# A two-layer graph network: first stage in another order, head scores with 128 rows and fp32r edges

### Which function is being tuned?

```python
# x: (64, 128, 256) f32, adj: (64, 128, 128) int32; H = 8 heads of 32, L = 3 layers
def heads(x, A, W_proj, W_att, b_att):
    xh = (x @ W_proj).reshape(B, N, H, 32).transpose(0, 2, 1, 3)
    s = a_src[..., :, None] + a_dst[..., None, :] + b_att        # a_src, a_dst = xh @ W_att halves
    s = where(A > 0, leaky_relu(s, 0.2), -1e30)
    return relu(softmax(s) @ xh)                                   # heads side by side: (B, N, 256)

def layers(x, A):
    mask = A + eye > 0
    for l in range(3):
        s = where(mask, leaky_relu(x @ w_src[l] + (x @ w_dst[l]).T + b[l], 0.2), -inf)
        h = layernorm(x + softmax(s) @ x, g1[l], beta1[l])
        x = layernorm(h + gelu(h @ W1[l] + b1[l]) @ W2[l] + b2[l], g2[l], beta2[l])
    return x

x = layernorm(x + heads(x, adj, ...))
x = layernorm(x + layers(x, adj))
```

### What does the change do?

The edge mask `edge0` is fp32r instead of bf16, and the head scores use an fp32r identity for it. The selecting matrix and the row tiles have 128 rows instead of 40 and 36; the added ones are zero. `sd_waste` has four rows that are used in turn. In the first stage the turning and projection of the next group come two to three heads earlier in the slot on PE and ACT, the scores of its heads 0 and 1 move from the start of the next slot to the end of this one, and the products of `weights_bias` are issued one `f` at a time between a head's turning and its sum (where a slot has no heads, ahead of the loop), each with its own increment.

```diff
--- before.py
+++ after.py
@@ -126,8 +126,9 @@
         prep_col = sb("prep_col", [P, 1])
         ident = sb("ident", [P, P])
         ident_b = sb("ident_b", [P, P], BF16)
+        ident_r = sb("ident_r", [P, P], F32R)
         off_diag = sb("off_diag", [P, P], BF16)
-        KR = 32 + H
+        KR = P
         sel = sb("sel", [KR, H], F32R)
         half_neg = sb("half_neg", [P, G])
 
@@ -135,7 +136,7 @@
         xin = sb("xin", [P, RX, G, D])
         xs = sb("xs", [P, RS, G, D])
         adj_in = sb("adj_in", [P, G, N], I32)
-        edge0 = sb("edge0", [P, RE0, G, N], BF16)
+        edge0 = sb("edge0", [P, RE0, G, N], F32R)
         edge1 = sb("edge1", [P, RE1, G, N], BF16)
         nT_hi, nT_lo = (sb(f"nT_{p}", [P, KD, NG], F32R) for p in ("hi", "lo"))
         gelu = sb("gelu", [P, RG, NG])
@@ -157,8 +158,8 @@
 
 
         sd = sb("sd", [P, 2, 2 * G])
-        sd_waste = sb("sd_waste", [P, 2 * G, D], BF16)
-        rows1 = sb("rows1", [32 + G, P], F32R)
+        sd_waste = sb("sd_waste", [P, 4, D], BF16)
+        rows1 = sb("rows1", [KR, P], F32R)
         w1 = sb("w1", [P, NG])
         pT = sb("pT", [P, NG])
         neg_max1 = sb("neg_max1", [P, G])
@@ -387,7 +388,7 @@
                 pool.wait_ge(s_edge0, k + 1)
                 if k >= RE1:
                     pool.wait_ge(s_z, rank[k - RE1, L - 1] + 1)
-                pool.tensor_tensor(edge1[:, k % RE1, :, :], edge0[:, k % RE0, :, :],
+                pool.tensor_tensor(edge1[:, k % RE1, :, :], f32(edge0[:, k % RE0, :, :]),
                                    spread(off_diag[:, :].rearrange("p (o n) -> p o n", o=1), [P, G, N]),
                                    ALU.mult).then_inc(s_edge1, 1)
 
@@ -598,6 +599,9 @@
                 for f in range(FT):
                     if k is not None:
                         head_exp(k, f // 2, f)
+                    if xk < TEAM and f == 5:
+                        head_rows(xk)
+                    if k is not None:
                         if f % 2 and f < FT - 1:
                             head_leaky(k, f + 1)
                             head_leaky(k, f + 2)
@@ -609,12 +613,13 @@
                         for part in range(KD):
                             nT_part(*after, part)
                     if xk < TEAM:
-                        if f in (3, 4):
-                            xT_part(xk, f - 3)
-                        if f >= 4:
-                            xh_part(xk, f - 4)
-                        if f == 5:
-                            head_rows(xk)
+
+                        if f == 1:
+                            xT_part(xk, 0)
+                        if f == 3:
+                            xT_part(xk, 1)
+                        if 3 <= f < 7:
+                            xh_part(xk, f - 3)
                     if f == 5 and later:
                         exponential(*later)
                 if after:
@@ -695,15 +700,14 @@
             nr = NB + 2 * NK
             pe.transpose(T[:, 0:nr], rows_in, ident[0:nr, 0:nr]).then_inc(s_cols_ps, 1)
 
-            def weights_bias(b):
+            def weights_bias(b, f):
                 l, k = blocks[b]
-                pe.wait_ge(s_cols, 1)
-                pe.wait_ge(s_stage[b % RS], 16 * (b // RS + 1))
+                if f == 0:
+                    pe.wait_ge(s_cols, 1)
+                    pe.wait_ge(s_stage[b % RS], 16 * (b // RS + 1))
                 c = NB + NK + l * KD + k
-                for f in range(FT):
-                    mm = pe.matmul(U1[:, k * NB + l * FT + f:k * NB + l * FT + f + 1],
-                                   stage(b)[:, f * P:(f + 1) * P], cols[:, c:c + 1], start=True, stop=True)
-                mm.then_inc(s_bmm, 1)
+                pe.matmul(U1[:, k * NB + l * FT + f:k * NB + l * FT + f + 1],
+                          stage(b)[:, f * P:(f + 1) * P], cols[:, c:c + 1], start=True, stop=True).then_inc(s_bmm, 1)
 
             def turn_x(k, part, turned):
 
@@ -744,7 +748,7 @@
                     pe.wait_ge(s_xb_free, 3 * k + 3)
                     pe.wait_ge(s_edge0, k + 1)
                 bank_ = score_bank(k, h)
-                pe.matmul(bank_[:, :], ident_b[:, :], edge0[:, k % RE0, :, :].rearrange("p g n -> p (g n)"),
+                pe.matmul(bank_[:, :], ident_r[:, :], edge0[:, k % RE0, :, :].rearrange("p g n -> p (g n)"),
                           start=True, stop=False)
                 pe.matmul(bank_[:, :], spread(sel[:, h:h + 1], [KR, P]), rows0[:, :], start=False, stop=True)\
                   .then_inc(s_hz, 1)
@@ -784,10 +788,9 @@
                 pe.wait_ge(s_edge1, k + 1)
                 pe.matmul(T[:, :], ident_b[:, :], edge1[:, k % RE1, :, :].rearrange("p g n -> p (g n)"),
                           start=True, stop=False)
-                K = 32 + G
                 for g in range(G):
                     c = slice(g * P, (g + 1) * P)
-                    mm = pe.matmul(T[:, c], spread(sel[0:K, g:g + 1], [K, P]), rows1[:, :],
+                    mm = pe.matmul(T[:, c], spread(sel[:, g:g + 1], [KR, P]), rows1[:, :],
                                    start=False, stop=g == G - 1)
                 mm.then_inc(s_z, 1)
 
@@ -849,18 +852,31 @@
 
             def first_slot(j):
                 k, xk, after, later = early_of(j, 1), either(j, 0, 0), unit(j + 1), unit(j + 2)
+                if k is None:
+                    for b in weight_blocks(j):
+                        for f in range(FT):
+                            weights_bias(b, f)
                 for f in range(FT):
                     if k is not None:
                         if f == 0:
-                            for h in range(4):
-                                wait(pe, s_hw, k * H + h - 1)
+                            for h in (2, 3):
+                                pe.wait_ge(s_hw, k * H + h - 1)
                                 head_scores(k, h)
+                            if j == -2:
+                                pe.wait_ge(s_bias, 1)
                         turn_head(k, f, 0)
+                        for b in weight_blocks(j):
+                            weights_bias(b, f)
                         head_sum(k, f // 2, EARLY[f // 2], f % 2, (k + 1) * G)
+                        if xk < TEAM and f == 1:
+                            turn_x(xk, 0, 0)
                         if f in (1, 3):
                             for h in (f + 3, f + 4):
-                                wait(pe, s_hw, k * H + h - 1)
+                                pe.wait_ge(s_hw, k * H + h - 1)
                                 head_scores(k, h)
+                    elif f == 1:
+                        pe.wait_ge(s_wp_ready, 1)
+                        turn_x(xk, 0, 0)
                     if f == 0 and after:
                         pe.wait_ge(s_xb_free, 3 * TEAM)
                         aggregate(*after)
@@ -871,17 +887,19 @@
                     if after and f >= 5:
                         if f == 5:
                             pe.wait_ge(s_src, TEAM * G)
-                            pe.wait_ge(s_bias, 1)
                         up(*after, f - 5)
                     if xk < TEAM:
-                        if f in (3, 4):
-                            if xk == 0 and f == 3:
-                                pe.wait_ge(s_wp_ready, 1)
-                            turn_x(xk, f - 3, 0)
-                        if f >= 4:
-                            project(xk, f - 4, 0)
-                        if f == 5:
+                        if f == 2:
+                            turn_x(xk, 1, 0)
+                        if 2 <= f < 6:
+                            project(xk, f - 2, 0)
+                        if f == 4:
                             dst_rows(xk)
+                        if f == 7:
+
+                            for h in (0, 1):
+                                wait(pe, s_hw, xk * H + h - 1)
+                                head_scores(xk, h)
                     elif f == 7:
                         for part in range(2):
                             turn_x(xk, part, TEAM * H)
@@ -898,8 +916,6 @@
                         if after:
                             pe.wait_ge(s_nT_lo, rank[after] * KD + KD)
                         turn_probs(*later)
-                for b in weight_blocks(j):
-                    weights_bias(b)
 
             def slot(j):
                 now, after, later = unit(j), unit(j + 1), unit(j + 2)
@@ -986,6 +1002,7 @@
             for first in (0, 32):
                 some = slice(first, first + H)
                 prep(dve.tensor_copy(sel[some, :], ident[some, some]))
+            dve.tensor_copy(ident_r[:, :], ident[:, :])
             dve.tensor_copy(ident_b[:, :], ident[:, :]).then_inc(s_wp_ready, 1)
             dve.wait_ge(s_cols_ps, 1)
             dve.tensor_copy(cols[:, :], T[:, 0:NB + 2 * NK]).then_inc(s_cols, 1)
@@ -1011,7 +1028,7 @@
             def weights_lo(b):
                 l, k = blocks[b]
                 dve.wait_ge(s_hi_done, b + 1)
-                dve.wait_ge(s_bmm, b + 1)
```

(8 more changed lines are left out.)

### What does the profiler show before the change?

How to read it: one execution, slowest core, us unless ns; L and a number is a source line. 1 busy time by engine, 2 the same in 40 slices (tenths; PEclk the granted TensorE clock), 3 DMA queues, 4 the chain that set the end, 5 groups by cost and what they waited for, 6 DMA issues and landing times.

```text
span 2041.6 us, 26937 instructions
## 1 busy us (share of the span) xinstructions
PE 1885.4 (92%) x8883; PEld 1500.9 (74%) x8961; DVE 1253.4 (61%) x3744; ACT 1031.9 (51%) x2542; POOL 830.0 (41%) x1003
## 2 busy tenths in 40 slices
PE   5777769999999999999999999999999999999996
PEld 3545447777777778777778777777777778888885
DVE  4234355556565777666574867566565877676666
ACT  3243335565565565565565565564565564344431
POOL 4101121344353543444353543443453534455454
PEclk7555559999999999999999999999999999999998
DMA  5000000000000000000000000100000000000001
GB/s 204 30 27 16 16 0 1 0 17 1 6 1 1 16 22 26 25 13 1 6 1 1 16 22 27 37 1 1 6 1 1 11 11 16 6 1 1 0 1 42
DMA packets 31017, 32.28 MB, mean 16 GB/s; under 512 B 1288, under 2 KB 29216, under 8 KB 30880
## 3 DMA queue, kind: packets, MB, share of 16 engines
q1 hardware_dynamic: 29328, 27.27, 4.0%
q10 hardware_dynamic: 1424, 3.28, 0.4%
q0 software_dynamic: 128, 0.02, 0.0%
HBM read 22.17 MB, written 8.39 MB: 15 GB/s over the span
## 4 chain that ended last, share of the span: by engine, by line
PE 71%; ACT 18%; issue 5%; DVE 4%; DMA 1%; POOL 0%; ACTq 0%; POOLq 0%; DVEq 0%
PE bank L846 24%; ACT w L547 7%; PE bank L773 7%; PE bank L689 7%; PE bank L691 6%; PE bank L690 6%; PE bank L810 4%; PE bank L761 3%; PE bank L749 2%; PE bank L730 2%; ACT w L573 2%; ACT L573 2%; PE bank L819 2%; ACT L590 2%; PE bank L737 1%
## 5 line engine op out<-in xcount | busy, mean ns | idle before, releaser
L846 PE MATMUL bank<-w,gelu 128*128 128x256 f32 x3072 | 736.6, 383 | 1.2 <-DVE xs L1141 1.0
L846 PEld LDWEIGHTS bank<-w,gelu 128*128 128x128 f32 x3072 | 565.1, 190 | 103.2 <-issue 30.2
L590 ACT ACTIVATE gelu<-bank,bias 128x512 f32<-128x512 f32 x384 | 266.1, 693 | 555.8 <-PE bank L691 555.1
L689 PE MATMUL bank<-nT_hi,w_hi 128*128 128x512 f32 x768 | 364.7, 475 | 13.2 <-ACT gelu L590 11.8
L691 PE MATMUL bank<-nT_hi,w_lo 128*128 128x512 f32 x768 | 303.6, 395 | 0.0
L690 PE MATMUL bank<-nT_lo,w_hi 128*128 128x512 f32 x768 | 303.5, 395 | 0.0
L404 POOL TENSOR_TENSOR xin<-xin,heads_out 128x256 f32<-128x256 f32 (+1 forms) x52 | 45.6, 876 | 533.0 <-DVE heads_out L1059 533.0
L396 POOL TENSOR_TENSOR rstd_n<-vareps_n,half_neg 128x4 f32<-128x4 f32 x96 | 97.4, 1014 | 341.9 <-DVE vareps_n L1072 341.9
L773 PEld LDWEIGHTS bank<-xh,hT 128*128 128x128 f32 x1024 | 153.9, 224 | 77.0 <-DVE hT L1049 42.3
L547 ACT ACTIVATE w<-w,top,edged 128x128 f32<-128x128 f32 x512 | 204.0, 485 | 0.0
L773 PE MATMUL bank<-xh,hT 128*128 128x34 f32 x1024 | 158.0, 305 | 44.8 <-DVE hT L1049 29.6
(11 more groups left out here) (115 smaller groups left out, 2556.8 us busy)
## 6 DMA issues: line engine op xcount, KB each, us to landing
xin<-in_x_dram SPq DMA_DIRECT2D x16, 512.0 KB, 4.4
out_dram<-xs SPq DMA_DIRECT2D x16, 512.0 KB, 2.8
adj_in<-in_adj_dram SPq DMA_DIRECT2D x16, 256.0 KB, 2.9
xs<-in_L_gnn_W_dram SPq DMA_DIRECT2D x6, 512.0 KB, 10.3
w<-in_L_gnn_W_dram SPq DMA_DIRECT2D x3, 1024.0 KB, 8.6
attw<-in_L_gnn_attn_w_dram ACTq DMA_DIRECT2D x1, 768.0 KB, 9.4
gamma<-in_L_gnn_g_dram ACTq DMA_DIRECT2D x2, 384.0 KB, 12.4
shift<-in_L_gnn_beta_dram ACTq DMA_DIRECT2D x2, 384.0 KB, 13.1
```

What stands on the lines that cost most here:

```text
L590: act.activation(gelu[:, e % RG, :], up_bank[f % 2][:, :], ACT.Gelu, bias=bias1[:, l * FT + f:l * FT + f + 1]).then_inc(s_g, 1)
L689: pe.matmul(dst, a_hi, b_hi, start=first, stop=False)
L846: mm = pe.matmul(half(down_bank[g], g), gelu[:, e % RG, c], w2[:, l, f, :], start=f == 0 and g % 2 == 0, stop=f == FT - 1 and g % 2 == 1)
```

### How fast was the old version?

| what | value |
|---|---|
| time, median of three | 2040.41 us (2039.27 to 2042.3) |
| profiled execution: its time, its span | 2043.31 us, 2041.6 us |
| PE busy | 1885.4 us (92%) |
| PEld, DVE, ACT, POOL busy | 1500.9, 1253.4, 1031.9, 830.0 us |
| PE in 40 slices, tenths | 5777769999999999999999999999999999999996 |
| PEclk in 40 slices, tenths | 7555559999999999999999999999999999999998 |

### What was expected?

Until about 305 us a chain PE, ACT, DVE, PE at half clock bounds the kernel, from about 315 us a nearly full PE. About 40 us (order), 18 (dense scores) and 5 (early heads) make about 63: 1975 us, range 1938 to 2004.

### Did it help?

The edit saved 3.8% of the run time.

The changed kernel takes 1960.44 us (median of 4, 1958.34 to 1969.48) against 2039.94 us for the kernel before on the same chip: ratio 0.9617, 95% interval 0.9586 to 0.9648. It is faster by 79.5 us. The forecast was 1975 us with a range from 1938 to 2004 us.

What follows compares the result with a forecast made beforehand.

Steps and rivals of the forecast that it cites:

- the order's 40 us: First stage: 2 x 6.6 for beta products, 3 x 8 for the projection, 3 for scores put ahead; about 40 us.
- The dense stage: From about 315 us: scores in fp32r with 128 rows take 0.48 instead of 0.75 us a head; at most 26, counted 18.
- The early heads' scores: First stage: the 32 early heads' shorter score products add some 5 us.
- The beta products: First stage, two slots: 32 products ending a slot, 6.63 us on the chain, move into PE's waits for the hT copy.
- The projection's place: First stage, three slots: turning and projection two to three heads earlier let ACT run ahead; 2 us a head, 8 a slot.
- The scores of heads 0 and 1 put ahead: First stage: they shorten the restart by about 2 us a slot; 3 us in the sum.
- The clock: First stage: busier PE and full rows may bring back full clock in part; not sized, widens the range downwards.
- The fear of a lower clock in the dense stage: Dense stage: full-row fp32r products lower the granted clock, say to 0.94, giving 2080 us; chance of slower 0.03.

### Why was the prediction right, and where its sum was not?

The direction and the time were right: 1975 us forecast, 1960.44 us measured. The main cause of the 79.5 us is in two nearly equal parts that act in different stages. The new order of the first stage alone brought the kernel to 1999.85 us, 40.1 us less, and nothing of it in the dense stage. The full rows with fp32r edges in the old order brought it to 1998.72 us, 41.2 us less: 29.8 us in the dense stage and 14.3 us in the first. (The stages are parted at the fourth of the 48 divisions by the attention sums that each kernel has; such parts are read from the profiled executions, here 3 us further apart than the medians.) Of that pair the rows do all: the changed kernel with bf16 edges again took 1958.27 us, with 40 and 36 rows again 2009.13 us.

In the sum, the order's 40 us agree with the 40.1 us measured alone by luck, as none of its three terms came out as sized. In the changed kernel the first stage saved 55.2 us, where 45 were counted (40 for the order, 5 for the scores of the early heads), and the dense stage 29.8 us, where 18 were.

**The dense stage was sized too small, and for a reason that is half wrong.** The forecast put down the slow score products to changes of type or of rows, and counted 18 us, with a discount because the types still change at the self-edge scores. The type is not what costs: with bf16 edges and 128 rows the dense stage gained 31.4 us, with fp32r edges and 40 rows it lost 2.0; fp32r edges cost 1.6 us in it, with either number of rows. What costs time is that the load of a matrix with 40 or 36 rows is not overlapped with the product ahead of it (it stood idle for 0.36 us), nor the load behind it with its own product (0.24 us). The self-edge scores, which were discounted, are part of the gain, since their 36-row matrix became 128 rows too: in the last slots, which hold no head's scores, a slot takes 28.74 us instead of 29.09. If that holds in each of the 44 slots behind the fourth division, it makes 15.4 of the 29.8 us. A head's score products went from 0.75 to 0.47 us as forecast, which for the 90 heads that lie there could have been 25 us; but only 14.4 us are left for them. The gain is uneven: three slots in a row went from 43.16, 36.80 and 34.10 us to 42.57, 35.75 and 32.84. Less the 0.35 us, the first, with two heads, gained 0.12 us a head, and the others, with three each, 0.23 and 0.30. Which waits took the rest was not followed up.

**The early heads' scores were sized too small.** Some 5 us were counted for the shorter products of the 32 heads of the first stage. Full rows and fp32r edges saved 14.3 us there in the old order and 55.2 - 38.0 = 17.2 us in the new one, with 24 and 35 us less of half clock, that is of time at 1.2 GHz from 28 us to where the full clock comes to stay. How much of it is the products and how much the clock was not separated.

**The beta products were worth more than their place on the chain.** These are the products of `weights_bias`. The forecast took 6.6 us of them from the end of each of two slots, 13 us. Put back at the end alone, they cost 20.6 us. The restarts behind them (from a group's last head to the next group's first) grew by 5.7 and 3.5 us only, 9.2 us together; in the first of them, one of DVE's two low-part steps of 1.28 us runs beside them. The rest is clock: the steps from a slot's second head to its last, whose order is the same but for these products, took 33.6 and 37.8 us instead of 28.6 and 33.5, 9.3 us in the two slots, while the step from the first head to the second of the first slot, at half clock in both, takes 3.60 us either way. The half clock of the first stage lasted 203 us instead of 159.

**The projection's place was named rightly and sized too small.** Three slots at 8 us were counted, 24 us, because ACT's reading of the projection stood between the exponentials that PE waits for. That was the mechanism: with turning and projection put back alone, ACT's readings stand before the exponentials in the chain again, and the kernel lost 33.6 us. In its profiled execution the three slots were longer by 16.5, 11.7 and 7.4 us. Only the last is near the 8 us of the estimate. The full clock lasted 6.8 us longer in each of the first two slots when the projection was early, and as long in the third; by the worth of the clock below that is 5 to 7 us, so the place itself brings about 30 us (an estimate from these figures).

The losses of the beta products and of the projection can't be added to the order's part: each was measured with all else in place, and together they make 54.2 us, more than the 40.1 us of the order alone.

**The scores of heads 0 and 1 put ahead bring 0.2 to 1.2 us, not 2 us a slot.** In the sum they stand with 3 us, which is less than 2 us for each of three slots. With the beta products at the end and these scores already ahead, the restart took 18.1 and 18.45 us, nearly as in the kernel before (18.3 and 18.6). Where no beta product is involved, it went from 12.5 to 11.3 us. No run moved these scores alone.

**The clock was left out of the sum.** The forecast said that a fuller PE and full rows might bring the full clock to part of the first stage, and widened the range for it. It came: the half clock of the first stage went from 261 to 159 us, of which the stage's own shortening is 57. The order alone leaves 194 us, the rows and type alone 237 us. What that is worth in time can only be bounded. In the steps between the heads that two kernels with the beta products at different places have in common, the full clock lasted 6.7 and 10.5 us longer in two slots and saved 9.3 us, 0.54 us for each us; between the changed kernel and the one with bf16 edges it is 2.3 us for 6.8 us in one slot, 0.34. The first stage had 278 - 261 = 17 us of full clock from 28 us on before, and 221 - 159 = 62 us after. The 45 us more are thus worth 15 to 24 us of the 55; this is an estimate, since no run held the clock fixed while it changed the order.

What brought the full clock earlier is shown for the beta products only. In the first 9.6 us behind the first copy of a turned head (hT) in the second slot, all at half clock, PE was busy for 8.69 us with these products in its waits and got the full clock at 51.3 us; with them at the end it was busy for 7.46 us and got it at 65.1 us. The rows' part is open: with the new order but the old rows and types PE was busy for 9.32 us, and the full clock came at 60.0 us. The Trainium skill, "TensorE: Matmul & The Clock Gate", section "What's actually happening", says that the array's clock is throttled by default and released according to how busy PE has been. The first pair agrees with it; the third kernel, busier by the profile and released later, shows that the profile's busy time doesn't settle it.

**The fear of a lower clock in the dense stage was unfounded.** The strongest way to a slower kernel was that full rows might lower the clock there to 0.94. It stayed at 1.00 from 310 to 1900 us in both kernels.

### What carries over to other kernels?

Where PE is full, look for weight loads that start only after the product ahead has streamed ("issue" before a PEld row): a selecting or bias matrix with few rows may cost an exposed load on both its sides, and here zero rows up to 128 removed it at no cost in products. In a stage that is a chain between engines, move work of the next item out from between this item's steps on the engine in the middle, and put independent products into PE's waits. At half clock the second may do more than it removes: here the full clock came earlier with the waits filled.

### What did the runs show that was not expected?

- A 40-row load (0.18 us) after a 128-row product of the same type stood idle 0.36 us, while a 128-row load (0.20 us) behind a bf16 load started in the same 10 ns. With 40 rows, fp32r edges are no better than bf16 ones: the edge product's distance to the next start was 0.33 us against 0.32.
- The self-edge scores have 128-column products of 36 rows; their exposed loads cost 0.35 us a slot in a stage where PE is 97% busy.
- Four executions of the kernel with the new order alone took 1995.3 to 2005.7 us and four of the changed kernel 1958.3 to 1969.5 us, against 1997.6 to 2000.8 us for the old order with full rows. Why the new order spreads more was not followed up.
- The moving of the beta products, 6.63 us at half clock for a slot's, out of PE's waits to the end of the slot made the half clock of the first stage 44 us longer.
